# Moving the first head's pairs and the first gate batch on VectorE, and unpacking nibbles in another form

## The edit

In the prologue VectorE computes head 0's pairs and remainders, which GpSimd did, around the statistics of head 1. ScalarE rounds each half of them in another order with its other work. The first gate batch's bits and values move from before the first weighing to between later weighings of head 0. The unpacking first masks out each nibble and then joins it with itself shifted left by 3, where it masked the size and the sign apart and joined the two. The bits between size and sign that this leaves are cleared by the later mask.

```diff
--- before.py
+++ after.py
@@ -246,11 +246,11 @@
         packed_gu = sb("packed_gu", [P, GW], I32)
 
 
-        gate_size, gate_sign = x1[:, X1_SLOTS - 2, :].bitcast(I32), x1[:, X1_SLOTS - 1, :].bitcast(I32)
+        gate_nibbles, gate_marked = x1[:, X1_SLOTS - 2, :].bitcast(I32), x1[:, X1_SLOTS - 1, :].bitcast(I32)
         spare = even_words[:, 2 * GW - DW - 6 * DN - 2 * DN:2 * GW]
         packed_dn = spare[:, 0:DW]
-        sizes = [spare[:, DW + n * DN:DW + (n + 1) * DN] for n in (0, 1)]
-        signs = [spare[:, DW + n * DN:DW + (n + 1) * DN] for n in (2, 3)]
+        dn_nibbles = [spare[:, DW + n * DN:DW + (n + 1) * DN] for n in (0, 1)]
+        dn_marked = [spare[:, DW + n * DN:DW + (n + 1) * DN] for n in (2, 3)]
         unpacked = spare[:, DW + 4 * DN:DW + 8 * DN]
         peaks_at = sb("peaks_at", [P, 32], F32)
         peaks_row = sb("peaks_row", [32, P + 1], F32)
@@ -757,10 +757,10 @@
             scale_rows(0)
             take_c(0)
             make_q(0)
+            pairs_high(0, 0)
             take_q(0)
+            pairs_high(0, 1)
             scale_rows(1)
-            pairs_high(0, 0)
-            pairs_high(0, 1)
             act.dma_start(packed_gu[:, head_words:GW], gu_packed[:, head_words:GW]).then_inc(gu_loaded[1], 16)
             act.dma_start(packed_dn, dn_packed).then_inc(dn_loaded, 16)
             act.wait_ge(small_in, 32)
@@ -901,11 +901,7 @@
 
             pool.wait_ge(zeroed, 4)
             q_scalars(0)
-            pairs(0, 0)
-            pairs(0, 1)
-            pairs_low(0, 0)
             q_scalars(1)
-            pairs_low(0, 1)
             pairs(1, 0)
             pairs(1, 1)
             pairs_low(1, 0)
@@ -968,6 +964,23 @@
                 dve.wait_ge(c_recip, n + 1)
                 dve.tensor_scalar(small(head, C32), small(head, CREC), 32.0, None, ALU.mult).then_inc(c32_ready, 1)
 
+            def first_pairs(n):
+
+                if n == 0:
+                    dve.wait_ge(c_cols_ready, 2)
+                g = slice(4 * n, 4 * n + 4)
+                first = c_cols[:, g, 0:HALF]
+                dve.tensor_tensor(pair32[:, g, 0:4 * HALF].rearrange("p g (d c) -> p g d c", d=4),
+                                  spread(first, 0, 4), spread(first, 8, 4), ALU.mult).then_inc(pairs_ready, 1)
+                dve.tensor_tensor(pair32[:, g, 4 * HALF:PAIRS], c_cols[:, g, 0:32], c_cols[:, g, 32:64],
+                                  ALU.mult).then_inc(pairs_ready, 1)
+
+            def first_low(n):
+                dve.wait_ge(pairs_hi, n + 1)
+                g = slice(4 * n, 4 * n + 4)
+                dve.tensor_tensor(pair_lo[:, 0, g, :], pair32[:, g, :], pair_hi[:, 0, g, :],
+                                  ALU.subtract).then_inc(pairs_lo, 1)
+
             def weigh(head, n):
 
                 m = head * LB + n
@@ -1049,22 +1062,15 @@
                 if batch == 0:
                     dve.wait_ge(dn_loaded, 16)
                 words = packed_dn[:, batch * n:(batch + 1) * n]
+                dve.tensor_scalar(dn_nibbles[0][:, 0:n], words, 0x0F0F0F0F, None, ALU.bitwise_and).then_inc(bits_done, 1)
+                dve.tensor_scalar(dn_nibbles[1][:, 0:n], words, 4, 0x0F0F0F0F, ALU.logical_shift_right,
+                                  ALU.bitwise_and).then_inc(bits_done, 1)
                 for odd in range(2):
-                    size, sign = sizes[odd][:, 0:n], signs[odd][:, 0:n]
-                    if odd:
-                        dve.tensor_scalar(size, words, 4, 0x07070707, ALU.logical_shift_right,
-                                          ALU.bitwise_and).then_inc(bits_done, 1)
-                        dve.tensor_scalar(sign, words, 1, 0x40404040, ALU.logical_shift_right,
-                                          ALU.bitwise_and).then_inc(bits_done, 1)
-                    else:
-                        dve.tensor_scalar(size, words, 0x07070707, None, ALU.bitwise_and).then_inc(bits_done, 1)
-                        dve.tensor_scalar(sign, words, 3, 0x40404040, ALU.logical_shift_left,
-                                          ALU.bitwise_and).then_inc(bits_done, 1)
-                for odd in range(2):
-                    size, sign = sizes[odd][:, 0:n], signs[odd][:, 0:n]
-                    dve.wait_ge(bits_done, bits[0] + 2 * odd + 2)
-                    dve.tensor_tensor(size, size, sign, ALU.bitwise_or).then_inc(bits_done, 1)
-                bits[0] += 6
+                    dve.wait_ge(bits_done, bits[0] + 1 + odd)
+                    nibbles = dn_nibbles[odd][:, 0:n]
+                    dve.scalar_tensor_tensor(dn_marked[odd][:, 0:n], nibbles, 3, nibbles, ALU.logical_shift_left,
+                                             ALU.bitwise_or).then_inc(bits_done, 1)
+                bits[0] += 4
 
             def down_values(batch):
                 t0, count = DOWN_BATCHES[batch]
@@ -1074,7 +1080,7 @@
                     dve.wait_ge(bits_done, bits[0] - 1 + odd)
                     for late in range(2):
                         dve.tensor_scalar(words[:, :, odd, late, :],
-                                          sizes[odd][:, 0:n].rearrange("p (t j) -> p t j", t=TB),
+                                          dn_marked[odd][:, 0:n].rearrange("p (t j) -> p t j", t=TB),
                                           1 if late else 9, -0x71FF7200, ALU.logical_shift_left,
                                           ALU.bitwise_and).then_inc(bits_done, 1)
                 bits[0] += 4
@@ -1101,25 +1107,23 @@
                 first, count = GATE_BATCHES[batch]
                 at, n = gate_words(batch)
                 dve.wait_ge(gu_loaded[batch > 0], 16)
-                words, size, sign = packed_gu[:, at:at + n], gate_size[:, 0:n], gate_sign[:, 0:n]
-
-                dve.tensor_scalar(words[64:P], words[64:P], 4, None, ALU.logical_shift_right).then_inc(bits_done, 1)
-                dve.wait_ge(bits_done, bits[0] + 1)
-                dve.tensor_scalar(size, words, 0x07070707, None, ALU.bitwise_and).then_inc(bits_done, 1)
-                dve.tensor_scalar(sign, words, 3, 0x40404040, ALU.logical_shift_left,
+                words, nibbles, marked = packed_gu[:, at:at + n], gate_nibbles[:, 0:n], gate_marked[:, 0:n]
+                dve.tensor_scalar(nibbles[64:P], words[64:P], 4, 0x0F0F0F0F, ALU.logical_shift_right,
                                   ALU.bitwise_and).then_inc(bits_done, 1)
-                dve.wait_ge(bits_done, bits[0] + 3)
-                dve.tensor_tensor(size, size, sign, ALU.bitwise_or).then_inc(bits_done, 1)
-                bits[0] += 4
+                dve.tensor_scalar(nibbles[0:64], words[0:64], 0x0F0F0F0F, None, ALU.bitwise_and).then_inc(bits_done, 1)
+                dve.wait_ge(bits_done, bits[0] + 2)
+                dve.scalar_tensor_tensor(marked, nibbles, 3, nibbles, ALU.logical_shift_left,
+                                         ALU.bitwise_or).then_inc(bits_done, 1)
+                bits[0] += 3
 
             def gate_values(batch):
                 first, count = GATE_BATCHES[batch]
-                size = gate_size[:, 0:gate_words(batch)[1]]
+                marked = gate_marked[:, 0:gate_words(batch)[1]]
                 dve.wait_ge(bits_done, bits[0])
                 half = count * P // 2
                 for late in range(2):
                     start = first * P + late * half
-                    dve.tensor_scalar(gate_words_out[:, :, start:start + half], size.rearrange("p (b j) -> p b j", b=LB),
+                    dve.tensor_scalar(gate_words_out[:, :, start:start + half], marked.rearrange("p (b j) -> p b j", b=LB),
                                       1 if late else 9, -0x71FF7200, ALU.logical_shift_left,
                                       ALU.bitwise_and).then_inc(bits_done, 1)
                 bits[0] += 2
@@ -1166,15 +1170,16 @@
             dve.wait_ge(k_step, 7)
             dve.tensor_tensor(kp_split[:, 1, :], kp[:, :], kp_split[:, 0, :], ALU.subtract).then_inc(k_step, 1)
 
+            first_pairs(0)
+            first_pairs(1)
+            first_low(0)
             stats(1)
+            first_low(1)
 
             dve.wait_ge(scales_in, 32)
             dve.tensor_reduce(peaks_at[:, 0:1], gate_scales[:, :, :], AX_XY, ALU.max,
                               apply_absolute_value=True).then_inc(w_small, 1)
             dve.tensor_reduce(peaks_at[:, 1:2], scales[:, :], AX_X, ALU.max, apply_absolute_value=True).then_inc(w_small, 1)
-            gate_bits(0)
-            gate_values(0)
-
             dve.wait_ge(z_zeroed, 1)
             weigh(0, 0)
             dve.wait_ge(tanh_done, 2)
@@ -1186,9 +1191,11 @@
             stats(2)
             dve.wait_ge(step_ready, 1)
             dve.tensor_tensor(gate_s[:, :, :], gate_scales[:, :, :], gate_zeros[:, :, :], ALU.add).then_inc(step_ready, 1)
+            gate_bits(0)
             weigh(0, 2)
             dve.wait_ge(step_ready, 2)
             dve.reciprocal(gate_zeros[:, 0:LB - 1, :], gate_s[:, 1:LB, :]).then_inc(step_ready, 1)
```

(1 more changed line is left out.)

## The computation

```python
# convolution of all products of channels i, j of a head with a kernel of 512 taps
kv = jnp.einsum('bhil,bhjl->bijhl', k_, v_)
y = jnp.fft.irfft(jnp.fft.rfft(kv, n=2*L) * jnp.fft.rfft(ssm_kernel, n=2*L), n=2*L)[..., :L]
out = jnp.einsum('bijhl,bhil->bjhl', y + kv * D[None, None, None, :, None], q_)
...
# weights: eight 4-bit values (sign, exponent, mantissa) in each int32 word
nib = w[:, :, None] >> shifts & jnp.uint32(15)
vals = _FP4_LUT[nib.astype(jnp.int32)].reshape(out_f, in_p * 8)   # times a scale per 128
h = jax.nn.silu(gate) * up
y = jnp.einsum('bsi,hi->bsh', h, w_down)
return y / rms
...
x = x + tanh(g_xattn) * xattn(ctx, ctx, layernorm(x))
x = x + tanh(g_ffn) * ffn(layernorm(x))
```

## Baseline

| What | Value |
|---|---|
| time, median of 3 runs | 933.81 us (933.42 to 934.65) |
| the profiled execution's own time | 934.84 us |
| its span, first to last instruction | 933.0 us |
| TensorE matmul busy | 858.7 us (92%) |
| VectorE busy | 623.2 us (67%) |
| ScalarE busy | 593.4 us (64%) |
| GpSimd busy | 640.9 us (69%) |
| TensorE busy in 0 to 20 us | 2.20 us |
| TensorE busy in 25 to 35 us | 10.00 us |
| mean granted TensorE clock | 0.985 of full speed |

### One profiled run, no edit

How to read it: one execution, slowest core, us unless ns; L and a number is a source line. 1 busy time by engine, 2 the same in 40 slices (tenths; PEclk the granted TensorE clock), 3 DMA queues, 4 the chain that set the end, 5 groups by cost and what they waited for, 6 DMA issues and landing times.

```text
span 933.0 us, 14160 instructions
## 1 busy us (share of the span) xinstructions
PE 858.7 (92%) x4994; PEld 498.8 (53%) x4994; DVE 623.2 (67%) x1246; ACT 593.4 (64%) x964; POOL 640.9 (69%) x645
## 2 busy tenths in 40 slices
PE   2999677779999999999999999999999999999995
PEld 1888444445555555555555555555555555544442
DVE  7789899877666767677766767677677766511102
ACT  3335366776777776666766767676667666686653
POOL 6766544588888788878888888878887887121112
PEclk9999898999999999999999999999999999999998
DMA  5214010343433333433433432323443320000001
GB/s 162 64 49 112 23 35 14 79 82 82 92 75 79 82 67 89 80 88 89 93 91 92 92 71 80 74 70 86 91 89 90 90 70 12 12 12 11 12 12 56
DMA packets 80117, 64.14 MB, mean 69 GB/s; under 512 B 51312, under 2 KB 61168, under 8 KB 79920
## 3 DMA queue, kind: packets, MB, share of 16 engines
q1 hardware_dynamic: 79040, 61.06, 28.1%
q10 hardware_dynamic: 1008, 2.20, 0.8%
HBM read 54.71 MB, written 8.53 MB: 68 GB/s over the span
## 4 chain that ended last, share of the span: by engine, by line
PE 71%; DVE 12%; ACT 7%; POOL 4%; issue 4%; DMA 1%; ACTq 0%; POOLq 0%; DVEq 0%
PE conv L544 18%; PE gate_up L565 12%; PE gate_up L567 12%; PE y_sum L603 6%; PE y_sum L602 6%; PE y_sum L601 6%; ACT pair_hi L695 3%; ACT gate_up L727 3%; PE y_sum L521 2%; PE turn_a L490 2%; POOL pair L826 2%; DVE z L983 2%; DVE o_cols L1002 2%; PE turn_b L490 1%; PE gate_up L544 1%
## 5 line engine op out<-in xcount | busy, mean ns | idle before, releaser
L727 ACT ACTIVATE gate_up<-gate_up,step_scale 128x512 f32<-128x512 f32 x528 | 343.0, 661 | 197.3 <-PE gate_up L567 195.2
L565 PE MATMUL gate_up<-xn_cols,w_gu 128*128 128x512 f16 x704 | 269.1, 382 | 13.9 <-ACT gate_up L727 10.6
L567 PE MATMUL gate_up<-xn_cols,w_gu 128*128 128x512 f16 x704 | 268.4, 381 | 0.0
L544 PE MATMUL conv<-pair_hi,t_in 128*128 128x288 f16 x1184 | 243.9, 290 | 24.5 <-DVE z L991 16.7
L544 PEld LDWEIGHTS conv<-pair_hi,t_in 128*128 128x128 f16 x1184 | 115.7, 99 | 109.3 <-DVE z L991 23.1
L1002 DVE TENSOR_REDUCE o_cols<-z 128x128 f32<-128x1280 f32 x112 | 166.4, 1485 | 3.1 <-issue 0.3
L852 POOL TENSOR_TENSOR pair_lo<-pair,pair_hi 128x1152 f16<-128x1152 f32 x64 | 152.5, 2395 | 12.0 <-ACT pair_hi L695 11.8
L826 POOL TENSOR_TENSOR pair<-c_cols 128x1024 f32<-128x1024 f32 x64 | 144.6, 2260 | 17.7 <-ACT c_cols L679 14.6
L1035 DVE SCALAR_TENSOR_TENSOR silu_g<-gate_up,step_scale,silu_g 128x512 f32<-128x512 f32 x88 | 65.8, 748 | 136.0 <-PE gate_up L567 136.0
L983 DVE TENSOR_TENSOR z<-conv,q_cols 128x512 f32<-128x512 f32 x120 | 82.5, 688 | 79.7 <-PE conv L544 79.1
L544 PE MATMUL conv<-pair_lo,t_in 128*128 128x288 f16 x592 | 122.8, 290 | 0.0
(11 more groups left out here) (163 smaller groups left out, 1256.9 us busy)
## 6 DMA issues: line engine op xcount, KB each, us to landing
c_cols<-ctx_columns SPq DMA_DIRECT2D x24, 384.0 KB, 4.4
q_cols<-x_columns SPq DMA_DIRECT2D x24, 384.0 KB, 5.5
c_in<-ctx SPq DMA_DIRECT2D x64, 128.0 KB
t_in<-toeplitz_taps SPq DMA_DIRECT2D x32, 256.0 KB, 5.6
out<-x SPq DMA_DIRECT2D x64, 128.0 KB
x_in<-x SPq DMA_DIRECT2D x62, 128.0 KB
col_factors<-factor_rows SPq DMA_DIRECT2D x12, 192.0 KB, 4.9
more_factors<-factor_rows SPq DMA_DIRECT2D x12, 192.0 KB, 4.7
```

Source lines behind the costliest of these rows:

```text
L544: mm = pe.matmul(conv_home(head, n)[:, half, 0:PAIRS], w, m[:, head % 2, 2 * b + half, :], start=(b == 0 and part == 0 and m is pair_hi), ...
L565: pe.matmul(bank, w, xn_cols[:, g % 2, 0, k, :], start=(k == 0), stop=False, skip_group_check=(k > 0))
L567: mm = pe.matmul(bank, w, xn_cols[:, g % 2, 1, k, :], start=False, stop=True, skip_group_check=(k > 0))
L727: act.activation(bank, bank, ACT.Copy, scale=step_scale[:, k, up * IC + u:up * IC + u + 1]).then_inc(step_scaled, 1)
```

## Measured

Run time stayed within half a per cent, down by 0.49%.

| | Before | After |
|---|---|---|
| time, median of 6 runs each | 934.56 us (933.42 to 935.59) | 931.00 us (929.19 to 931.53) |
| the profiled execution's own time | 934.84 us | 931.08 us |
| its span | 933.0 us | 929.3 us |
| VectorE busy | 623.2 us | 621.4 us |
| GpSimd busy | 640.9 us | 630.8 us |

The ratio after to before is 0.9951 with a 95% interval of 0.9938 to 0.9963. The kernel is faster by 3.6 us by the medians, and by 4.6 us by the ratio (0.0049 x 934.56).

The account below looks back on a forecast made before the run. The prediction took the kernel as bound at its start by a chain through head 0's pairs, later by a nearly full TensorE. Savings of 3.1 + 1.6 = 4.7 us, taken as 4.3 us, gave 929.5 us, range 926.3 to 932.6.

Parts of the forecast that it names:

- head start of TensorE: At the start: with head 0's pairs on VectorE, the first convolution starts at about 17.0 us, 3.1 us earlier.
- the shorter unpacking of the weights: In later gate and down batches: one full-width mask pass fewer, about 0.42 us a batch, 1.6 us in all.
- the count of four: VectorE leads the chain in part of the stretches where five or six batches lie; four savings counted, 1.6 us.
- this just keeps the 3.1 us: At the first weighing, close to 21 us: the 3.1 us stays, as the first gate batch moves under TensorE's work.
- passes of 2 us more than their like: Some VectorE instructions take 2 us more than their like, and may move onto or off the chain.

## Review

### Why the prediction was right in its sum and wrong in its parts

The forecast was 929.5 us with a range of 926.3 to 932.6 us; the kernel took 931.0 us. Direction and size held. The sum was made of 3.1 us for a head start of TensorE (the first head's pairs made on VectorE, so that the first convolution starts earlier) and 1.6 us for the shorter unpacking of the weights. The runs give these two terms nearly the opposite sizes: about 0.9 us for the pairs and the moved gate batch together, and about 3.6 us for the unpacking. One term was about 2 us too large and the other about 2 us too small, so that the sum held is luck.

**The main cause of the measured outcome is the shorter unpacking of the weights.** With it undone in all nine batches and all else kept, the kernel took 934.55 us, so only 0.9 us of the gain was left against the 935.42 us of the kernel before in the same set of runs; as the only change to the kernel before, it gave 931.51 us against the same 935.42 us. The forecast took 0.42 us for each batch and counted four of nine on the chain. The size of one was about right: a gate batch's bits went from three short passes and a join to two and a join, and one late batch took 5.75 us and not 6.25 us. The step that failed is the count of four, which rested on no measurement: 3.6 us is between eight and nine times 0.42 us. The four late batches (90 to 168 us) alone gave some 1.9 us between the 15th and 27th weighings (82.03 us with the old form there, 80.12 us with the new), and the whole kernel took 932.73 us with the old form in them. The five early ones cost 1.0 us when put back (932.01 us). How the 3.6 us are shared between early and late is not settled by these runs.

TensorE's clock does not explain this gain. At the same mean granted clock of 0.983 the changed kernel took 930.93 to 931.53 us, and 934.03 to 935.21 us with the old unpacking. In the profiles with and without the shorter unpacking as the only change, 0.97 us lies between the 27th and 28th weighings, where TensorE ran at 0.50 of its clock behind a wait of 3.29 us for VectorE, and at 1.00 behind one of 2.84 us. The changed kernel's own profile does not have this piece: behind a wait of 2.83 us TensorE ran at 0.59 and 0.56 there, and the step took 8.02 us where it took 7.78 us before.

**The head start came, and most of it did not reach the end.** The forecast said that the first convolution would start at about 17.0 us, held by the taps, 3.1 us earlier than before. It started at 17.29 us, held by the taps, 2.82 us earlier. The first weighing was forecast close to 21 us and came at 19.41 us, and TensorE kept its lead through three sums. The step that failed is "this just keeps the 3.1 us, as the first gate batch ... now lies in its later idle time". In its new place the batch runs against the remainders that GpSimd computes, its value passes take 5.14 us instead of 1.49 us, TensorE waits 3.52 us for the fourth weighing, and the sum behind the wait takes 3.81 us instead of 2.21 us at half the clock. At the sixth sum TensorE is 1.42 us ahead of the kernel before (48.31 against 49.73 us). With the batch put back in front of the first weighing, the head start is gone (the first weighing starts at 22.55 us, and at 21.95 us before the change) and the time is 930.91 us, the same. With the pairs put back on GpSimd and the batch left in its new place, the time is 934.22 us, 2.7 us more than with the shorter unpacking alone (931.51 us). So pairs and move hold each other up: the pairs give TensorE a lead, and the move spends it. A gain from the pairs alone (931.51 to 930.91 us) lies inside the uncertainty.

**Long VectorE passes.** The forecast allowed for passes of 2 us more than their like moving about, and had no reason for them. The traces have one. In the eight profiles 59 VectorE instructions took over 1.5 us more than the shortest of their kind. Each began 0.02 to 0.70 us after the start of a GpSimd instruction of over 2.2 us, and ended after its end; 54 of them ended later than GpSimd by their own shortest time less 0.12 to 0.15 us, as if nearly all their work had waited for that end. At 33.50 us in the changed kernel VectorE's pass starts 0.03 us after GpSimd's remainder (33.47 to 35.83 us) and ends at 36.38 us; its like took 0.69 us. The Trainium skill, "SBUF — State Buffer", § Who interferes with whom, says that the two engines share a port pair, that a VectorE instruction with two SBUF inputs contends with a GpSimd instruction that reads SBUF, that one in a two-port mode contends with GpSimd too, and that the later one fully blocks. This case's trace agrees in its times: the pass reads and writes SBUF alone, and 35.83 us plus 0.69 us is 36.52 us, close to the 36.38 us seen. The pass has one input, so by that section it would be one in a two-port mode; the traces show its wait, not its mode. The first pass of a weighing has one input in PSUM and one in SBUF; in the kernel before one took 0.69 us at 34.35 us, its usual time, while GpSimd's remainder ran from 33.34 to 35.72 us. That section has the same for instructions with one SBUF input outside the two-port modes.

### What to carry to other kernels

On the engine that leads the chain, fewer instructions in a recurring helper can be worth more than a head start for another engine: take the passes out everywhere first, and test each part of a change by itself, as two parts can be mis-sized and their sum still come out. A slot that looks idle is free only if the shared path is: look at what GpSimd runs in the stretch into which VectorE's SBUF-to-SBUF work is moved. Where a gain at the start is claimed, follow the same event, such as the n-th weighing, down both traces until the difference no longer changes.

### What the runs showed of the hardware

The order in which VectorE and GpSimd arrive decides which of the two is held up, and by very little. One kernel differed from the changed one only by the old unpacking in its last four batches. It has the same instructions up to about 90 us, and yet its 15th weighing starts at 83.98 us and not at 85.48 us. This is VectorE in it, where the moved batch writes its values:

```profile
31.62 2.87 DVE L1158 TENSOR_SCALAR w_gu<-x 128x512 int32<-128x512 int32 x2
34.53 0.70 DVE L1164 TENSOR_SCALAR w_gu<-w_gu 128x2048 f16<-128x2048 f16 x1
35.15 0.68 DVE L996 TENSOR_TENSOR z<-gate_up,q_cols 128x512 f32<-128x512 f32 x1
```

and this is its GpSimd:

```profile
31.68 2.53 POOL L852 TENSOR_TENSOR pair_lo<-pair,pair_hi 128x1152 f16<-128x1152 f32 x1 [2.26 <-ACT pair_hi L695]
...
34.64 2.82 POOL L852 TENSOR_TENSOR pair_lo<-pair,pair_hi 128x1152 f16<-128x1152 f32 x1
```

Here VectorE's last pass came first, by 0.11 us: it took 0.70 us and ended at 35.23 us, and GpSimd's remainder took 2.82 us, not 2.36 us. In the changed kernel GpSimd came first, by 0.03 us, and VectorE's pass took 2.88 us. The 4th weighing starts 1.15 us earlier (35.15 against 36.30 us). The 12 runs of the kernel with the old unpacking in its last four batches spread from 930.73 to 935.75 us, and the 21 and 22 of the kernel before over 3.2 us in each set. The spread goes with TensorE's mean granted clock: of the kernel before, the 14 runs at 0.990 took 933.26 to 935.11 us and the 11 at 0.981 to 0.983 took 935.61 to 936.56 us. That near ties between VectorE and GpSimd lead to different waits, and so to different clocks, is argued and was not tried by itself.

After long waits TensorE was granted 0.50 of its clock in some runs and its full clock in others at the same place in the program: 0.50 in 171 to 173 us of the kernel before (behind a wait of 3.29 us), 1.00 in 167 to 173 us with the shorter unpacking as the only change (2.84 us), and 0.59 and 0.56 in 167 to 171 us of the changed kernel (2.83 us). So two waits of the same length were followed by different clocks. All eight kernels wait for VectorE in this place. The three with the old unpacking in the late batches wait 3.29 to 3.31 us, and the first two matmuls behind the wait take 0.66 us together; the clock is lower by then (0.87 in 165 to 167 us with the old unpacking in the last four batches, where the wait ends at 167.41 us). The five with the new one wait 2.83 or 2.84 us, and the first two take 0.42 us, or 0.51 us in one; in four of them the clock then falls to its lower level for part of the next 6 us, and in the one with the shorter unpacking as the only change it does not. What decides between these stays open. The step from the 27th to the 28th weighing took 7.78 us in the kernel before, 6.81 us with the shorter unpacking as the only change, 8.02 us in the changed kernel, and 9.23 us with the old unpacking in the last four batches.
